# Expert steps planned in three phases, the first seventeen between the last batches' stages

### What is the reference?

```python
h = layernorm(x) * (1 + ca) + sa
x = x + ga * attn(h)                 # q k^T * decay, no softmax; group norm over the sequence; W_o
h = layernorm(x) * (1 + cb) + sb     # 4096 tokens of 128
logits = h @ router_w.T + router_b
topk_vals, topk_idx = top_k(logits, 2)
topk_w = softmax(topk_vals)
for e in range(8):
    cw = sum(where(topk_idx == e, topk_w, 0))
    y = gelu(h @ w1[e].T + b1[e]) @ w2[e].T + b2[e]      # 128 -> 512 -> 128
    out = out + y * cw
x = x + gb * layernorm(out + h)
```

### What does the change do?

Rows of an expert are planned in blocks of 256 as soon as a block is sure to be full: 9 steps from the first two batches, 8 from three, the last 22 from all four. The first 17 steps are put between the remaining stages: slot k holds stage k+8 of batch 2 (up to 15), stage k of batch 3, and then step k. The three plans are made in stage 14 of batch 1, and in stage 12 of batches 2 and 3. SyncE waits, before steps 0, 9 and 17, for the scatters of the batches in question. All loops over steps are unrolled. Results and destinations have 8 buffers in place of 2; the PSUM banks for transposed rows and for the output have one in place of two. ScalarE and no longer VectorE makes the high part of the rows. One activation in place of four makes a group of four normalised tiles, and the rows for the scatter are copied once, not twice. The final scales go into steps 19 to 25, and the early work on VectorE is spread over more tiles.

```diff
-ROUNDS = -(-STEPS // RING)
-LAST_ROUND = STEPS - RING * (ROUNDS - 1)
+SENT = 8
+
+PHASES = [(1, 0, 9), (2, 9, 17), (3, 17, STEPS)]
 EPS = 1e-5
 EPS_FFN = 1e-12
 
@@ -69,9 +70,11 @@
 STAGES = 16
 
 
-AFTER_TILES = [(3, 0), (2, 8), (3, 1), (3, 2), (2, 9), (3, 3), (3, 4), (3, 5), (2, 10), (3, 6), (2, 11), (2, 12),
-               (3, 7), (2, 13), (3, 8), (2, 14), (3, 9), (2, 15), (3, 10), (3, 11), (3, 12), (3, 13), (3, 14), (3, 15)]
-EARLY_TILES = (0, 1, 6, 7)
+SLOTTED = 16
+PLANNED = [(1, 14), (2, 12), (3, 12)]
+LATE = 19
+RETURNS = {1: (0, 1), 2: (1, 2), 3: (2, 3), 8: (3, 5), 9: (5, 7), 10: (7, 9), 11: (9, 11), 16: (11, 16)}
+EARLY_TILES = (0, 1, 2, 3, 4, 5, 6)
...
+        HID = [sb(f"HID_{f}", SLOTS) for f in range(FC)]
+        RES = [sb(f"RES_{n}", SLOTS) for n in range(SENT)]
...
+        MEANS = [GM] * (BATCHES - 1) + [SC[3][:, 0:2]]
+        HB, ROWB, OUTB = bank[1:5], bank[5][:, 0:SLOTS], bank[6][:, 0:SLOTS]
...
-            if stage:
-                remaining_stages(stage)
...
+        def slot_stages(k, *kinds):
+
+            for b, s in ((2, k + STAGES - TPB), (3, k)):
+                if s < STAGES:
+                    for stage in kinds:
+                        stage(b, s)
...
+            def load_weights(i):
+                for n, (b, first, end) in enumerate(PHASES):
+                    if i == first:
+                        sp.wait_ge(plan_ready, 2 * (n + 1))
                 need(sp, res_ready, i - RING + 1)
                 e = sp.value_load(cols(STEP_EXPERT, i, 1), min_val=0, max_val=EXPERTS - 1)
-                sp.dma_start(EW[r][:, :], experts[bass.ds(e, 1)].rearrange("a p n -> p (a n)")).then_inc(ew_loaded[r], 16)
-
-            def load_rows(i, r):
+                sp.dma_start(EW[i % RING][:, :], experts[bass.ds(e, 1)].rearrange("a p n -> p (a n)"))\
+                  .then_inc(ew_loaded[i % RING], 16)
+
+            def load_rows(i):
+                for b, first, end in PHASES:
+                    if i == first:
+                        for earlier in range(b + 1):
+                            sp.wait_ge(scattered[earlier], 16 * TOP_K * TPB)
+                        if b == BATCHES - 1:
+                            sp.wait_ge(padded, 16 * (EXPERTS + 1))
                 start = sp.value_load(cols(STEP_START, i, 1), min_val=0, max_val=EXPERTS * REGION)
-                if isinstance(i, int) and i == 0:
-                    sp.wait_ge(padded, 16 * (EXPERTS + 1))
-                    sp.wait_ge(scattered, 16 * TOP_K * TILES)
-                sp.dma_start(IN[r][:, :].rearrange("p (n d) -> p n d", d=ROW),
+                sp.dma_start(IN[i % RING][:, :].rearrange("p (n d) -> p n d", d=ROW),
                              dispatch[bass.ds(start, SLOTS), :].rearrange("(n p) d -> p n d", p=P))\
-                  .then_inc(in_loaded[r], 16)
-
-            def load_step(i, r):
-                if not (isinstance(i, int) and i < RING):
-                    load_weights(i, r)
-                load_rows(i, r)
-
-            sp.wait_ge(plan_ready, 3)
-            for r in range(RING):
-                load_weights(r, r)
-            expert_loop(sp, load_step)
-
-
-            for p in range(2):
-                sp.wait_ge(sent_back[p], 16 * NS * ((STEPS + 1 - p) // 2))
+                  .then_inc(in_loaded[i % RING], 16)
+
+            for i in range(RING):
+                load_weights(i)
+            for i in range(STEPS):
+                if i >= RING:
+                    load_weights(i)
+                load_rows(i)
...
-            def send_back(i, r):
-                p = r % 2
-
-                need(pool, tick_done, i)
-                need(pool, res_ready, i + 1)
-                nc.gpsimd.tensor_tensor(tick[:, 0:1], tick[:, 1:2], tick[:, 1:2], ALU.add).then_inc(tick_done, 1)
+            def send_back(i):
+                at = i % SENT
+                pool.wait_ge(res_ready, i + 1)
                 for n in range(NS):
                     nc.gpsimd.indirect_dma_start(
-                        returned, bass.IndirectOffsetOnAxis(DEST[p][:, n:n + 1], 0),
-                        RES[p][:, n * P:(n + 1) * P], None,
-                        bounds_check=TOP_K * TOKENS - 1, oob_is_err=False).then_inc(sent_back[p], 16)
-
-            expert_loop(pool, send_back)
+                        returned, bass.IndirectOffsetOnAxis(DEST[at][:, n:n + 1], 0),
+                        RES[at][:, n * P:(n + 1) * P], None,
+                        bounds_check=TOP_K * TOKENS - 1, oob_is_err=False).then_inc(sent_back[at], 16)
+
+            for k in range(SLOTTED + 1):
+                slot_stages(k, b_stage)
+                for i in range(*RETURNS.get(k, (0, 0))):
+                    send_back(i)
+            for i in range(SLOTTED, STEPS):
+                send_back(i)
...
+            def rows_high(i):
+                act.wait_ge(inT_ps, i + 1)
+                need(act, hid_ps, (i - 1) * FC)
+                nc.scalar.activation(ROW_HI[i % 2][:, :], ROWB, ACT.Copy).then_inc(row_hi, 1)
+
+            def gelu(i):
+                if i < STEPS - 1:
+                    split_w1(i + 1)
                 for f in range(FC):
-                    need(act, hid_ps, i * FC + f + 1)
+                    act.wait_ge(hid_ps, i * FC + f + 1)
                     if f == 0:
                         need(act, moe_ready, i)
-                    nc.scalar.activation(HID[f][:, :], bank[f][:, 0:SLOTS], ACT.Gelu,
-                                         bias=EW[r][:, FF + FC * P + f:FF + FC * P + f + 1]).then_inc(hid_ready, 1)
-
-            split_w1(0, 0)
-            expert_loop(act, gelu)
+                    nc.scalar.activation(HID[f][:, :], HB[f][:, 0:SLOTS], ACT.Gelu,
+                                         bias=EW[i % RING][:, FF + FC * P + f:FF + FC * P + f + 1]).then_inc(hid_ready, 1)
+                if i < STEPS - 1:
+                    rows_high(i + 1)
+
+            slot_stages(0, b_last, b_first, b_stage)
+            split_w1(0)
+            rows_high(0)
+            for i in range(STEPS):
+                if i:
+                    slot_stages(i, b_last, b_first, b_stage)
+                if i == 13:
+                    pad_regions()
+                gelu(i)
...
+            slot_stages(0, b_first, b_stage)
+            pe.wait_ge(YT_ready, TILES)
+            pe.wait_ge(s_ready, TILES)
             transpose_rows(0)
-            ring_round(0, False)
-            with pe.Fori(1, ROUNDS - 1) as turn:
-                ring_round(turn, False)
-            ring_round(ROUNDS - 1, True)
+            for i in range(STEPS):
+                if i:
+                    slot_stages(i, b_first, b_stage)
+                first_layer(i)
+                if i < STEPS - 1:
+                    transpose_rows(i + 1)
+                second_layer(i)
...
+            def plan_steps(n):
+
+                b, first, end = PHASES[n]
+                N, final = end - first, b == BATCHES - 1
+                now = lambda name, per=1: work[name][:, 0:N * per]
+                if final:
+                    link(v.tensor_tensor(work["count"], COUNT[:, :], table("start"), ALU.add))
+                    v.tensor_copy(FILLED[:, :], work["count"]).then_inc(filled_ready, 1)
+                    dve.wait_ge(filled_ready, 1)
+                link(v.tensor_scalar(work["count"], COUNT[:, :], 0.0 if final else 1.0 - SLOTS, None, ALU.add))
+                link(v.tensor_tensor(pairs(work["begun"], FS), per_row(work["count"], FS), pairs(table("fill"), FS),
+                                     ALU.is_gt))
+                link(v.tensor_reduce(work["steps"], pairs(work["begun"], FS), AX.X, ALU.add))
+                if n:
+                    link(v.tensor_tensor(work["steps"], work["steps"], taken[:, 0:EXPERTS], ALU.subtract))
...
+                link(v.tensor_scalar(now("start"), now("start"), float(EXPERTS * REGION), None, ALU.min))
+                link(v.tensor_scalar(now("expert"), now("expert"), float(EXPERTS - 1), None, ALU.min))
+                v.tensor_copy(STEP_START[:, first:end], now("start")).then_inc(plan_ready, 1)
+                v.tensor_copy(STEP_EXPERT[:, first:end], now("expert")).then_inc(plan_ready, 1)
+                dve.wait_ge(plan_ready, 2 * (n + 1))
...
+            def last_scales(n):
+
+                if n == 0:
+                    gate_size(3)
+                if n == 1:
+                    gate_sign(3)
+                if n == 2:
+                    link(v.tensor_tensor(three(LNW), three(gate), spread(wgt("ln_w")), ALU.mult))
+                    link(v.tensor_tensor(three(LNB), three(gate), spread(wgt("ln_b")), ALU.mult))
+                if n >= 3:
+                    b = n - 3
+                    link(v.tensor_tensor(y4[:, b], x4[:, b], cols(LNB, b).unsqueeze(1).broadcast_to((P, TPB, P)), ALU.add))
+
+
             def b_stage(b, s):
+                if (b, s) in PLANNED:
+                    plan_steps(PLANNED.index((b, s)))
...
+            slot_stages(0, b_stage)
+            split_w1(0)
```

(196 more changed lines are left out.)

120 lines of the change are left out of this document (36 added, 84 removed).

### What does the profiler show before the change?

How to read it: one execution, slowest core, us unless ns; L and a number is a source line. 1 busy time by engine, 2 the same in 40 slices (tenths; PEclk the granted TensorE clock), 3 DMA queues, 4 the chain that set the end, 5 groups by cost and what they waited for, 6 DMA issues and landing times.

```text
span 452.2 us, 12714 instructions
## 1 busy us (share of the span) xinstructions
PE 350.6 (78%) x4576; PEld 297.5 (66%) x4576; DVE 280.3 (62%) x853; ACT 190.7 (42%) x486; POOL 246.1 (54%) x258
## 2 busy tenths in 40 slices
PE   3789969989896989966340009999999999998830
PEld 2567747868684868856240009999999999994310
DVE  4475866666883574654648305776777776760594
ACT  1333324455434524144410205665666666660253
POOL 3363423243288632782377733777777777763173
PEclk9999969999996885885555558999999999999975
DMA  8400000000011000110015822777888888843933
GB/s 305 112 2 4 3 1 3 4 3 4 1 39 37 26 2 2 44 37 18 7 54 144 270 67 86 225 231 241 249 242 241 249 242 238 248 139 83 282 86 109
DMA packets 40526, 49.54 MB, mean 110 GB/s; under 512 B 4363, under 2 KB 33039, under 8 KB 40354
## 3 DMA queue, kind: packets, MB, share of 16 engines
q1 hardware_dynamic: 33490, 39.27, 30.5%
q0 software_dynamic: 4544, 8.47, 5.4%
q10 hardware_dynamic: 2448, 1.20, 0.9%
HBM read 37.16 MB, written 12.67 MB: 110 GB/s over the span
## 4 chain that ended last, share of the span: by engine, by line
PE 51%; POOL 17%; DVE 14%; issue 7%; DMA 6%; ACT 3%; SPq 1%; DVEq 0%; ACTq 0%; POOLq 0%
PE SCORES L835 13%; POOL dispatch L458 11%; PE SCORES L715 4%; PE SCORES L693 3%; POOL rstd L409 3%; PE SCORES L719 2%; PE SUMS L702 2%; PE SUMS L703 2%; PE bank L823 2%; PE SUMS L677 2%; PE SUMS L825 2%; PE SUMS L823 2%; PE SUMS L824 2%; PE bank L824 2%; PE bank L825 2%
## 5 line engine op out<-in xcount | busy, mean ns | idle before, releaser
L474 POOL DMA_INDIRECT returned<-h,DEST x78 | 77.3, 991 | 19.7 <-issue 19.1
L429 POOL TENSOR_TENSOR Qm<-QK,CONST 128x640 f32<-128x640 f32 x32 | 50.0, 1561 | 68.7 <-ACT QK L517 68.6
L835 PE MATMUL SCORES<-EW,yn 128*128 128x128 f32 x624 | 77.3, 278 | 0.2 <-ACT yn L631 0.2
L458 POOL DMA_INDIRECT dispatch<-ROWS,SLOT x64 | 64.1, 1002 | 23.1 <-issue 17.9
L835 PEld LDWEIGHTS SCORES<-EW,yn 128*128 128x128 f32 x624 | 73.7, 193 | 0.7 <-ACT yn L631 0.4
L969 DVE TENSOR_TENSOR PR<-SCORES,CONST 128x512 f32<-128x512 f32 x64 | 41.2, 685 | 27.3 <-PE SCORES L693 27.1
L631 ACT ACTIVATE yn<-bank,EW 128x256 f32<-128x256 f32 x78 | 32.8, 470 | 45.2 <-PE bank L825 45.1
L409 POOL TENSOR_TENSOR rstd<-var,minus_half 128x8 f32<-128x8 f32 x12 | 21.0, 1747 | 47.9 <-DVE var L897 47.9
L622 ACT ACTIVATE W_HI<-EW 128x512 fp32r<-128x512 f32 x39 | 24.6, 630 | 40.8 <-DMA EW<-experts 38.5
L811 PE MATMUL SCORES<-CONST,IN 128*128 128x128 f32 x78 | 15.4, 280 | 31.3 <-DMA IN<-dispatch 31.3
L715 PE MATMUL SCORES<-PR,V 64*32 64x64 f32 x2048 | 37.1, 233 | 0.0
(11 more groups left out here) (207 smaller groups left out, 857.3 us busy)
## 6 DMA issues: line engine op xcount, KB each, us to landing
EW<-experts SPq DMA_DIRECT2D x39, 578.0 KB
IN<-dispatch SPq DMA_DIRECT2D x39, 130.0 KB
X<-x SPq DMA_DIRECT2D x4, 512.0 KB, 9.6
PR<-returned SPq DMA_DIRECT2D x8, 256.0 KB, 4.4
EW<-returned SPq DMA_DIRECT2D x8, 256.0 KB, 4.8
out<-X SPq DMA_DIRECT2D x8, 256.0 KB, 2.3
returned<-h,DEST POOLq DMA_INDIRECT x78
CONST<-consts SPq DMA_DIRECT2D x1, 1244.0 KB, 8.5
```

The costliest lines, as they stand in the source:

```text
L429: nc.gpsimd.tensor_tensor(slots(Qm[p][:, :]), QK[p][:, 0:P].unsqueeze(1).broadcast_to((P, HPG + 1, P)), slots(const("queries")), ALU.mult) ...
L458: nc.gpsimd.indirect_dma_start(dispatch, bass.IndirectOffsetOnAxis(SLOT[:, at:at + 1], 0), ROWS[k][:, t * ROW:(t + 1) * ROW], None).then_i ...
L474: nc.gpsimd.indirect_dma_start(returned, bass.IndirectOffsetOnAxis(DEST[p][:, n:n + 1], 0), RES[p][:, n * P:(n + 1) * P], None, bounds_che ...
L835: last = mm(bank[6 + p][:, n * P:(n + 1) * P], HID[f][:, n * P:(n + 1) * P], EW[r][:, FF + f * P:FF + (f + 1) * P], start=(f == 0), stop=( ...
```

### How long did it take before?

| what | us |
| --- | --- |
| median of 3 runs (455.58 to 462.84) | 457.6 |
| the profiled execution | 454.0 |
| its span | 452.2 |
| TensorE (PE) busy | 350.6 |
| VectorE (DVE) busy | 280.3 |
| GpSimd (POOL) busy | 246.1 |
| ScalarE (ACT) busy | 190.7 |

### What happened to the run time?

The kernel now needs 3.8% less time.

The changed kernel takes 440.3 us (median of 4 runs, 435.4 to 445.9) where the kernel before takes 456.6: a ratio of 0.962, 95% interval 0.950 to 0.975. Executions fall into a faster and a slower state, and all ratios and intervals here are formed from the faster runs, so they need not be quotients of the medians. The ratios of the experiments are to the kernel before as run again beside them (457.6 us). The forecast was 419 us with a range of 405 to 436. The profiled execution has a span of 439.7 us.

A forecast was written before the change was run, and what follows sets the result against it. TensorE limits expert steps (3.43 us each); waits and GpSimd's scatters bound the stretch before them. Steps ending at 370 us plus a 44 us tail give 414 us, 38 below before; from the 457.6 median, 419 us, 80% range 405 to 436.

The forecast's parts named there:

- The idle stretch before step 0, and the start of step 0: Between last tile, about 203 us, and first rows at 269.5 us no step could start; changed, step 0 starts about 212 us.
- Seventeen slots in 80 us, 22 of them beyond the steps' own 58: Steps 0 to 16 between stages: 58 us at 3.43 us each, plus an estimated 22 us; step 17 starts near 292 us.
- the way to the slower side: Interleaved slots at half clock, scatters gating steps 9 and 17: 7.5 us per slot, about 460 us; slower by over 2%: 0.03.
- The gates, forecast as "about when the scatters have landed": Before step 17, near 292 us: batch 3's scatters expected to have landed about then; no separate cost given.
- The padding, in the forecast only something that has landed: Before step 17, near 292 us: padding expected to have landed about then; no separate cost given.
- The rest, forecast at 22 us: Stages and two plans, some 27 us of VectorE work unevenly in 17 slots, plus waits in fixed order: 22 us beyond steps.
- Twenty-two last steps at their old pace: From step 17 on, the last 22 steps take 75.5 us; final scales and slower loads add 2 us, ending at 370 us.
- The tail of 44 us: After the steps end at 370 us, the tail stays as before (408.4 to 452.2 us), giving a 414 us span.

### Why the forecast had the right side and too large a gain

The main cause of the measured 16 us is that the first steps no longer wait for the scatters of batches 2 and 3, which then run beside steps; putting the steps between the stages adds nothing to it. With all remaining stages run before step 0, and the three plans kept, the time from the last tile to step 17 is 116.2 us, against 116.4 in the changed kernel and 133.1 in the one before. With the padding issued by SyncE in both, the two orders take 437.2 us (stages first) and 437.9 (interleaved). Make step 0 of the kernel with the stages first wait for all scatters and the padding, and the stretch is 131.0 us again (458.1 us in all, against 443.0 with the waits in phases, one run each). Some 15 us of the gain are those waits; the other 2 are not pulled apart.

Times of steps below are from the start of one second layer, a step's last 16 matmuls, to the start of another; the gates are SyncE's waits before the rows of steps 9 and 17 for the scatters of batches 2 and 3.

- **The idle stretch before step 0, and the start of step 0.** Right: no step could start between 203 and 269.5 us before; step 0 was forecast at about 212 us, and its first matmul is at 212.8 us.
- **Seventeen slots in 80 us, 22 of them beyond the steps' own 58.** This is the step that failed: the slots took 102.8 us, 44 us beyond, so the steps ended at 393.7 us and not at 370. That stages stretch the slots was right. The 22 us were an estimate without a sum: the forecast's own figures, 27 us of VectorE work in 17 slots with 1.4 us free in each, leave 3, and the rest was allowed for uneven slots and waits. Gates and padding stood at nothing, as something that has landed by then; the gates were named only in the way to the slower side. The terms:
  - *The gates, forecast as "about when the scatters have landed", so at nothing.* With steps from 9 on reading rows that were there already, the 17 slots took 88.9 us: 13.9 us less. 9.5 of these are at step 9, whose rows came at 264.5 us; TensorE ran the next second layer at half clock (3.4 us and not 1.8). The forecast did not see that GpSimd's scatters of batch 2 start only at 233.6 us, behind the results of steps 0 to 2, and pause from 243.4 to 246.9 us for VectorE's variance, itself late by the plan.
  - *The padding, in the forecast only something that has landed.* ScalarE issued it ahead of step 13's gelus: nine DMAs, 9.6 us without an activation, and the step was 8.1 us late. Issued by SyncE instead it gave back 3.8 us (437.9 us), since the plan on VectorE ended at 290.2 us and held the same step, and the next load of rows then came late. With the gates gone as well, it gave back 1.7.
  - *The rest, forecast at 22 us.* With no gates and the padding on SyncE the slots still took 28.8 us beyond the steps, some 7 more than forecast; 2.6 of the 28.8 are a load late behind the padding. The steps behind the two plans, counted at 5 us each, are 5.6 and 5.4 us late. Switching ScalarE's function table between exp and gelu in steps 3 and 11, at 1.28 us each way, was not counted, nor was half clock at the start of the steps; what each of them costs is not pulled apart.
- **Twenty-two last steps at their old pace.** Right: 72.8 us from step 17 to step 38, and 72.0 before, though the rows have one PSUM bank in place of two.
- **The tail of 44 us.** Off by 2: 46 us from the end of the steps.
- **The way to the slower side**, slots of 7.5 us at half clock with gates at steps 9 and 17, came only in part: both gates did hold their steps, but a slot took 6.0 us on average and the granted clock from step 0 to step 17 was 0.84 of full. Its "about 460 us" is also too low for its own terms: 17 slots of 7.5 us are 47.5 us more than the 80 of the forecast, and 419 + 47.5 is about 467.

Why does interleaving hide nothing? Alone, the stages take 42 us and the padding 11 more, and then 17 steps take 59 us at full pace. From the last tile to step 0 and from there to step 17 it is 13.6 + 102.8 us interleaved, 56.8 + 59.4 with the stages first. In fixed slots each stage waits for its turn behind a step and each step for its stages, so batch 3's slots are ready at 284 us where they were at 244 with the stages first, and the scatters of batch 3, which release step 17, start 41 us later (286.0 and 245.0 us). With both gates gone the interleaved slots are 14 us faster, and 11 us faster than the stages first when SyncE issues the padding in both (100.3 and 111.1 us): what overlap won, the gates took back.

One row on ScalarE beside the Trainium skill: "ScalarE: Activation LUTs", section "What ACT_TABLE_LOAD costs", states about 1283 ns for the load and some 1380 ns of drain for every switch. The trace agrees on the first (1.28 us) and shows no drain of that size here: the load at 226.82 us follows a copy that began at 226.41 and took 0.39 us, and exp starts at 228.11 us. The measured 1.28 us decides.

The Trainium skill's "DMA: Bandwidth & Descriptors", section "Issuing engines are not separate DMA queues", says that issuing from several engines saves only sequencer time, which is usually small beside the DMA. Of one padding write that holds: 1.15 us of issue stand beside a median of 6.6 us from issue to landing. In sum it was not small: the eight issues with an address loaded from memory took 9.2 us of ScalarE's sequencer (288.04 to 297.23 us), the ninth 0.60, and ScalarE computed nothing meanwhile.

### What carries over to other kernels?

Before steps of one phase are put between the stages of another, measure the stages' time alone and ask what each order does to the chain that releases the later steps; if the steps delay that chain, the overlap is paid for at the gate. The cheap half of such a change, a plan from what is already certain so that transfers run behind compute, can be all of the gain, as here, and is worth measuring alone. Look for DMA issues with addresses from memory in the order of a busy engine: 1.15 us each here. On ScalarE they hold activations, and on SyncE the next load.

### What was not expected of the hardware?

- The same nine padding writes (130 KB each, in rows of 520 bytes), issued from 288 us on, landed in a median of 6.6 us when ScalarE issued them and 3.3 when SyncE did, and the DMA share from 286 to 300 us was 1.00 and 0.68. SyncE issued no load while it issued them (288.3 to 297.3 us). The first load of rows behind them took 4.3 us (4.4 with the gates gone), where loads behind a gate took 2.2 to 2.4; a weight load was issued just before it, and which of the two slowed it is not shown.
- Half clock comes back in the middle of the kernel. TensorE was idle for 4.5 us until step 9's rows came; the granted clock was 0.88 from 257 to 264.4 us and then 0.50 to 275 us, though TensorE was busy 10.50 us of these 10.60. Without the gate steps 7 to 9 took 9.5 us less, about twice the idle time. The Trainium skill ("TensorE: Matmul & The Clock Gate", "What's actually happening") names the same two levels, 1.2 GHz when idle and 2.4 GHz when busy; the trace agrees (0.50 here, and 1.00 in the steps of the kernel before from 313 to 409 us).
